# One extra 128x128x256 product per x product of levels 1 to 5 in a chunked gated delta-rule layer

**Profiler page.** How to read it: one execution, slowest core, us unless ns; L and a number is a source line. 1 busy time by engine, 2 the same in 40 slices (tenths; PEclk the granted TensorE clock), 3 DMA queues, 4 the chain that set the end, 5 groups by cost and what they waited for, 6 DMA issues and landing times.

```text
span 490.9 us, 22536 instructions; the slowest of 8 cores (469.7 to 490.9 us)
## 1 busy us (share of the span) xinstructions
PE 396.8 (81%) x10136; PEld 307.3 (63%) x10136; DVE 270.3 (55%) x614; ACT 191.2 (39%) x357; POOL 261.3 (53%) x241
## 2 busy tenths in 40 slices
PE   0855768999689987998699859998889868976987
PEld 0425438767566676568656746667666767766884
DVE  4132274439745974488527944387459636273464
ACT  1345544336434451446144712346344512211321
POOL 3003953668376755695467529465677419745300
PEclk9875885799969995999689975989799756896899
DMA  8102001000300020001200040001000240000200
GB/s 215 42 0 88 3 3 58 3 3 3 112 4 3 5 88 28 1 4 24 93 1 5 4 112 2 3 3 58 6 1 4 67 164 1 5 26 3 88 2 11
DMA packets 5424, 16.52 MB, mean 34 GB/s; under 512 B 848, under 2 KB 1744, under 8 KB 4944
## 3 DMA queue, kind: packets, MB, share of 16 engines
q1 hardware_dynamic: 4464, 14.48, 9.3%
q10 hardware_dynamic: 864, 0.60, 0.4%
HBM read 14.94 MB, written 0.13 MB: 31 GB/s over the span
## 4 chain that ended last, share of the span: by engine, by line
PE 68%; issue 11%; DVE 9%; ACT 7%; POOL 3%; DMA 1%; ACTq 0%; DVEq 0%; POOLq 0%
PE ps L485 14%; PE ps L549 6%; PE ps L564 5%; PE ps L657 5%; PE ps L516 4%; DVE k L1224 4%; PE ps L665 3%; PE ps L527 3%; PE ps L626 3%; PE ps L610 3%; PE ps L640 2%; PE ps L524 2%; PE ps L601 2%; PE ps L593 2%; PE ps L740 1%
## 5 line engine op out<-in xcount | busy, mean ns | idle before, releaser
L366 POOL TENSOR_TENSOR kq<-kq,level_matrices 128x640 f32<-128x640 f32 x48 | 66.8, 1392 | 121.3 <-PE ps L516 58.5
L1224 DVE SCALAR_TENSOR_TENSOR k<-level_matrices,wa,k 128x511 f32<-128x511 f32 (+2 forms) x48 | 58.7, 1264 | 18.5 <-ACT level_matrices L934 16.8
L370 POOL TENSOR_TENSOR k<-k,level_matrices 128x512 f32<-128x512 f32 x48 | 60.3, 1255 | 0.0
L549 PE MATMUL ps<-t_q,level_matrices 32*32 32x16 f32 x2048 | 28.2, 188 | 20.0 <-issue 10.4
L1045 ACT ACTIVATE level_matrices<-ps 128x128 f32<-128x128 f32 x40 | 11.3, 283 | 83.6 <-PE ps L549 81.9
L564 PEld LDWEIGHTS ps<-r_q,level_matrices 32*32 32x32 f32 x2560 | 29.9, 118 | 22.0 <-issue 15.5
L485 PE MATMUL ps<-xnT,wa 128*128 128x131 f32 (+1 forms) x128 | 39.0, 449 | 5.6 <-ACTq L936 4.1
L564 PE MATMUL ps<-r_q,level_matrices 32*32 32x16 f32 x2560 | 34.9, 189 | 10.4 <-issue 6.1
L1224 DVE SCALAR_TENSOR_TENSOR v<-level_matrices,wb,v 128x511 f32<-128x511 f32 (+2 forms) x48 | 40.1, 878 | 0.0
L549 PEld LDWEIGHTS ps<-t_q,level_matrices 32*32 32x32 f32 x2048 | 24.5, 117 | 24.6 <-issue 15.8
L516 PE MATMUL ps<-kq,k 128*32 128x16 f32 (+1 forms) x2560 | 33.1, 193 | 7.4 <-POOL k L370 3.8
(11 more groups left out here) (161 smaller groups left out, 850.0 us busy)
## 6 DMA issues: line engine op xcount, KB each, us to landing
wa<-in_rows_a SPq DMA_DIRECT2D x8, 652.0 KB, 5.7
wb<-in_rows_b SPq DMA_DIRECT2D x8, 392.0 KB, 3.5
wc<-in_o_w SPq DMA_DIRECT2D x8, 256.0 KB, 3.9
d<-in_w_gate SPq DMA_DIRECT2D x1, 1024.0 KB, 8.0
d<-in_w_up SPq DMA_DIRECT2D x1, 1024.0 KB, 10.0
level_matrices<-in_w_down SPq DMA_DIRECT2D x1, 1024.0 KB, 4.7
small<-in_small_w SPq DMA_DIRECT2D x1, 280.0 KB, 5.9
k_hat<-in_x SPq DMA_DIRECT2D x2, 128.0 KB, 3.4
```

The lines of the kernel that those rows point to most:

```text
L366: pool.tensor_tensor(second, second, before[:, :, 0].unsqueeze(2).broadcast_to([P, n, run]), ALU.mult)\
L370: pool.tensor_tensor(first, first, keys_before.unsqueeze(3).broadcast_to([P, PAIR, SEQ >> l, run]), ALU.mult).then_inc(sem["scaled"], 1)
L549: last = pe.matmul(x_small[quad(n), QH * cc:QH * (cc + 1)], in_blocks(at_q[l])[quad(n), cc, :], halves(t[quad(n), cc, :], l, 0), start=Tru ...
L1224: dve.scalar_tensor_tensor(y, x, taps[:, at:at + 1], y, ALU.mult, ALU.add)\
```

**Old kernel.**

| what | before |
|---|---|
| time, median of 3 runs (lowest to highest) | 493.0 us (492.9 to 498.85) |
| the profiled execution's own time | 492.69 us |
| its span on the slowest core | 490.9 us |
| spans of the eight cores | 469.7 to 490.9 us |
| mean granted TensorE clock of the cores, share of full | 0.829 to 0.873 |
| busy: PE / VectorE / GpSimd / ScalarE | 81% / 55% / 53% / 39% |
| chain that ended last: PE / issue / VectorE / ScalarE | 68% / 11% / 9% / 7% |

**Computes.**

```python
xn = layernorm(x)
q, k, v = (silu(short_conv(xn @ w)) for each of q, k, v)      # 4 taps
gk = -exp(A_log) * softplus(xn @ f_w1 @ f_w2 + dt_bias);  beta = sigmoid(xn @ b_w)
q, k = l2norm(q) * Dk**-0.5, l2norm(k)
def step(S, q_t, k_t, v_t, g_t, b_t):
    S = S * exp(g_t)[..., None]
    err = v_t - einsum('bhk,bhkv->bhv', k_t, S)
    S = S + b_t * (k_t outer err)
    return S, einsum('bhk,bhkv->bhv', q_t, S)
o = scan(step)                                                # in chunks of 128
o = rmsnorm(o) * o_norm_w * sigmoid(xn @ g_w1 @ g_w2 + g_b2)
out = x + o @ o_w + ffn(xn)          # ffn: Hadamard-rotated SwiGLU, 256 -> 1024 -> 256
```

**Modification.** In `x_product`, for levels 1 to 5, TensorE gets one more product ahead of the waits for the masked scores and the turned inverse. It takes 128 columns of the normalised input (`xnT`, first half of the width) as weights and 256 columns of the second half as moving data, all 128 rows, float32, and writes 256 columns of the bank `x_small`. Nothing reads that result: the x product that follows overwrites the part of the bank that is read later. There are 40 such products, five in each of eight groups. No wait, no semaphore and no other engine is touched.

```diff
@@ -537,6 +537,8 @@
             def x_product(g, l):
 
                 wait(pe, sem["r_updated"], STEPS * g)
+                if l > 0:
+                    pe.matmul(x_small[:, 0:BLK * Q], xnT[:, 0, 0:P], xnT[:, 1, 0:BLK * Q], start=True, stop=True)
                 pe.wait_ge(sem["at_ready"], (LEVELS - 1) * g + l + 1)
                 if l == 0:
                     pe.wait_ge(sem["r_begun"], g + 1)
```

**Estimate beforehand.** The prediction took TensorE to bound the kernel, busy for 81% of the span and on 68% of the chain. It summed 493 us + 7 us of extra products - 5 us from the clock to 495 us, range 484 to 503.5 us.

**After the run.** The kernel now needs 1.5% more time.

The changed kernel takes 500.0 us (median of 20 runs) against 493.05 us before: a ratio of 1.0148, 95% interval 1.0116 to 1.0180, which is 5.7 to 8.9 us of 493, in the middle 7.3 us slower, where 2 us was forecast.

The account below looks back on a forecast made before the run.

Parts of the forecast that it names:

- The price of a product: Levels 1 to 5: one extra product costs 0.26 us at the full clock, 0.52 us at level 5; 10.4 us total.
- The slow end of the forecast: Whole kernel: nothing is absorbed and the clock falls as before, all 10.4 us paid, 503.5 us; chance 0.16 slower by over 2%.
- What waits hide: Whole kernel: with TensorE on 68% of the chain, about 7 us of the 10.4 us added reach the end.
- Level 4 for nothing: Level 4: the extra product fits into TensorE's 0.97 us wait for the turned inverse and costs nothing.
- The clock: Levels 3 and 4: extra products delay the clock's fall, giving back about 0.65 us a group, 5 us in all.
- the empty stretch: TensorE's idle time around a burst of transfers, clock at a half until about 305 us; the clock was not expected to outlast it.

**Why the forecast came near although its price was wrong.**

- **Main cause.** The changed kernel is 1.48% slower because the 40 extra products, one ahead of each x product of levels 1 to 5, hold TensorE for 27.4 us on each core, and only 20.8 us of that is recovered (the terms are rounded): 12.1 us because the rest of TensorE's work runs faster (the mean granted clock rose from 0.849 to 0.875), 6.0 us in waits for other engines and 2.6 us in issue time, idle time in which TensorE waits for nothing that the profile shows. What is left, 6.6 us, is by how much the mean span of the cores grew (483.1 to 489.7 us); the slowest core's time grew by 7.3 us. The split is an account of two traces, of the first die's cores; the clock's part of it has an experiment of its own, below.
- **The price of a product: wrong by a factor of two.** The prediction took four records of the out product, 1.03 us together, for four products and priced one at 0.26 us. A float32 product is two records here, so the four were two products. One new product holds TensorE for 0.53 us at levels 1 and 2, at the full clock, and for 0.99 to 1.15 us where the clock stands at a half (middle values). The total was put at 10.4 us, level 4 left out as free, where 27.4 us was added. The slow end of the forecast, 503.5 us, rested on the same price.
- **What waits hide: too little.** The prediction hid a third of the price by the share of the chain that TensorE carries, 10.4 to 7 us, and level 4 in its wait. Waits and issue time together gave back 8.6 us. A share of the chain is no measure of how much slack stands behind one place: with the product at levels 1 and 2 alone, TensorE was held for 8.6 us more and the kernel got 1.9 us slower (a ratio of 1.0038, interval 1.0001 to 1.0075); with levels 3 and 4 alone it was held for 12.0 us and the kernel got 6.7 us slower (1.0135, 1.0061 to 1.0210).
- **Level 4 for nothing: half right.** The idle time of 0.97 us ahead of the x product of level 4 did shrink, to 0.29 us (mean of 56 iterations). But with the product at level 4 alone the issue time around it grew by about 0.4 us an iteration (2.17 to 2.61, standard errors 0.17 and 0.15), and the kernel measured 1.0034 times the time before (0.9997 to 1.0071). Free was not shown, nor shut out.
- **The clock: right in kind, too small and too local.** A later fall was forecast, worth 5 us, from levels 3 and 4. In the traces the half clock around the end of each iteration sets in 5.1 us ahead of the transposes of v (`turn_v`) where it did 7.6 us ahead of them before (standard errors 0.5 and 0.4). It ends 3.9 us after their start where it did 4.8, which the scatter (0.3 and 0.7) could make. In all there is 26 us less of it, and 12.1 us of TensorE's work came back. Nor was it a matter of levels 3 and 4: with the product at levels 1 and 2 alone, at levels 3 and 4 alone and at level 5 alone the mean clock rose alike, from 0.849 to 0.856, 0.857 and 0.857. That the clock would not outlast the empty stretch held: it still fell in every iteration. With products of the same columns on 32 rows and 32 columns of the array, TensorE was as busy (409.7 us against 408.4), but the clock stayed at 0.845 and the half clock at 148 us (148 before, 123 with the full array), and the kernel took 2.1% more than before. So the higher clock came with the use of the whole array here, and not with TensorE being busy.
- **Why 495 us was still near 500.** That was luck: two errors ran against each other. The price was put 17.0 us too low, and what comes back 12.4 us too low (5 us of clock and 3.4 us of slack against 20.8). The measured time lies in the range, but the sum that led to its middle does not hold.
- **What stays open.** Why levels 3 and 4 pay most of their price while levels 1 and 2 hardly pay, for 16 products each. Part of it is the products' own time, 12.0 us against 8.6, as at levels 3 and 4 some run at the half clock. Issue time gave back 1.1 us against 2.5 in the traces, and the clock rose alike, but no run isolates the rest. The long stops of TensorE are told of at the end: each ends shortly after a block of instructions lands. Why some blocks come later with the product at level 4 was not tried.

**What to carry to other kernels.**

Before a product is priced from a row, its count is held against the number of calls in the source: float32 products show up as two records each, and a price per record is half of the price per product. Extra products that keep the clock up have to be paid in TensorE's own time: here 26 us less of half clock gave back 12.1 us of it, for 27.4 us put in. The likely places for them are those where TensorE waits, or stops for instructions, anyway, and each place has to be tried by itself: the five choices of levels tried here cost between 1.1 and 5.4 us of mean span, and none gained.

**What the hardware showed beyond that.**

TensorE's long stops are stops for instructions. Before the change, core 6: the row after the x product of level 4, and the transfer queues between 283 and 294 us (packets, MB, share of the 16 engines):

```profile
293.39 1.28 PE L524 MATMUL ps<-kq,k 128*32 128x32 f32 x32 [4.27 <-issue]
```

```profile
q1 hardware_dynamic: 432, 1.33, 46.0%
q8 instruction: 2, 0.03, 1.1%
```

In these 11 us 1.33 MB of weights and two blocks of instructions were moved, at 284.0 and at 291.2 us, where such blocks begin 3.5 to 5.7 us apart from 259 to 284 us. TensorE resumed 2.2 us after the second was begun. The trace has 80 such blocks of 16 KB in all. The same holds all through: on the eight cores, all 71 idle times of TensorE over 1 us that the profile calls issue end 2.2 to 3.5 us after such a block was begun and 0.8 to 1.6 us after it landed, and after the change all 64 do so within the same bounds. That the weight loads delay the blocks is suggested by their timing alone. On these blocks, the Trainium skill, page "Runtime: NRT & Kernel Launch", section "Instruction fetch mechanics", states that an engine's instructions are refilled in 16 KiB blocks of 256, by the sequencer's own queue, and that the cost of crossing a block is mostly hidden. The size agrees with this trace; hidden it is not here, as those 71 stops take 17.8 us a core.

By the Trainium skill, page "TensorE: Matmul & The Clock Gate", section "Back-to-back issue gap", an isolated matmul of N columns follows the one ahead after N / 2.4 + 2.5 ns at the full clock, which gives an estimate of 109 ns for 256 columns. Here the two records of a float32 product start 215 ns apart at the least, and the whole product holds TensorE for 530 ns at levels 1 and 2; for float32 the measurement decides.
